# Query copies signalled in halves, and the token normalisation on ScalarE, in an eight-core transformer kernel

## The edit

The four query copies are signalled after the second and after the fourth, and the first exponential of the next tile stands between the halves on ScalarE. The first two score matmuls of a tile wait for the first half only. The token normalisation leaves VectorE for ScalarE, as an Identity activation with rstd as its scale and `mean_off` = -mean x rstd as its bias; GpSimd computes `mean_off` in one more operation. In ScalarE's list the normalisation of the tile three ahead stands before the query copies. The waits on the query copies elsewhere count two signals a tile.

```diff
+QPARTS = 2
...
-                nc.gpsimd.tensor_tensor(veps[tile.par][:], mv[tile.par][:, 1:2], lneps[:, 0:1], ALU.add).then_inc(s["veps_ready"], 1)
-                pool.wait_ge(s["veps_ready"], g.t + 1)
-                nc.gpsimd.tensor_tensor(rstd[tile.par][:], veps[tile.par][:], mhalf[:, 0:1], ALU.pow).then_inc(s["rstd_ready"], 1)
+                nc.gpsimd.tensor_tensor(veps[tile.par][:], mv[tile.par][:, 1:2], lneps[:, 0:1], ALU.add).then_inc(s["rstd_parts"], 1)
+                pool.wait_ge(s["rstd_parts"], 2 * g.t + 1)
+                later(pool, s["xn_ready"], g.t - 1)
+                nc.gpsimd.tensor_tensor(rstd[tile.par][:], veps[tile.par][:], mhalf[:, 0:1], ALU.pow).then_inc(s["rstd_parts"], 1)
+                pool.wait_ge(s["rstd_parts"], 2 * g.t + 2)
+                nc.gpsimd.tensor_scalar(mean_off[tile.par][:], mv[tile.par][:, 0:1], rstd[tile.par][:], -1.0, ALU.mult, ALU.mult)\
+                    .then_inc(s["rstd_ready"], 1)
...
+                def ln_apply(tile, l=l):
+
+                    g = tile + l * TILES
+                    act.wait_ge(s["rstd_ready"], g.t + 1)
+                    later(act, s["pre_done"], g.t - 1)
+                    nc.scalar.activation(xn[tile.par][:], X[:, tile.t, :], ACT.Identity, bias=mean_off[tile.par][:],
+                                         scale=rstd[tile.par][:]).then_inc(s["xn_ready"], 1)
+
...
-                def q_evac(tile, l=l):
+                def q_evac(tile, half, l=l):
...
-                    for q in range(QH):
+                    for q in range(QH // 2 * half, QH // 2 * (half + 1)):
...
+                    if has(tile + 3):
+                        ln_apply(tile + 3)
                     if has(tile + 2):
-                        q_evac(tile + 2)
+                        q_evac(tile + 2, 0)
+                    if has(tile + 1):
+                        exps(tile + 1, 0)
+                    if has(tile + 2):
+                        q_evac(tile + 2, 1)
                     if l == 0 and tile.t >= 2:
                         xrt_evac(tile.t - 2)
-                    if has(tile + 1):
-                        exps(tile + 1, 0)
                     if has(tile + 1):
                         exps(tile + 1, 1)
...
                     if q == 0:
-                        pe.wait_ge(s["q_evac"], g.t + 1)
                         pe.wait_ge(s["kbd_ready"], g.t + 1)
                     if q % 2 == 0:
+                        pe.wait_ge(s["q_evac"], QPARTS * g.t + b + 1)
...
-            def ln_apply(tile, l):
-
-                g = tile + l * TILES
-                dve.wait_ge(s["rstd_ready"], g.t + 1)
-                later(dve, s["pre_done"], g.t - 1)
-                nc.vector.tensor_scalar(xn[tile.par][:], X[:, tile.t, :], mv[tile.par][:, 0:1], rstd[tile.par][:],
-                                        ALU.subtract, ALU.mult).then_inc(s["xn_ready"], 1)
...
-                    if has(tile + 3):
-                        ln_apply(tile + 3, l)
```

More of the change, by code:

```diff
@@ L159, in build @@
         veps = [sb(f"veps{i}", [P, 1]) for i in range(2)]
-        rstd = [sb(f"rstd{i}", [P, 1]) for i in range(2)]
+        rstd, mean_off = ([sb(f"{n}{i}", [P, 1]) for i in range(2)] for n in ("rstd", "mean_off"))
         lneps = sb("lneps", [P, TILES])
@@ L378, in build @@
             "consts_set bo_scaled bo_added iota_set wva_set tanh_set "
-            "stats_ready statsp_ready mv_ready mvp_ready veps_ready vepsp_ready rstd_ready rstdp_ready xn_ready x_updated "
+            "stats_ready statsp_ready mv_ready mvp_ready rstd_parts vepsp_ready rstd_ready rstdp_ready xn_ready x_updated "
             "pre_done xk_evac v_proj v_evac v_rest ones_set q_done q_evac kbd_ready s_done smax_ready s_shifted e_ready "
@@ L773, in pt_evac @@
                                          ACT.Copy).then_inc(s["pt_evac"], 1)
+                ln_apply(Tile(0, 0))
+                ln_apply(Tile(0, 1))
                 xk_evac(Tile(0, 0))
-                q_evac(Tile(0, 0))
+                q_evac(Tile(0, 0), 0)
+                q_evac(Tile(0, 0), 1)
                 xk_evac(Tile(0, 1))
+                ln_apply(Tile(1, 0))
                 v_evac(Tile(0, 0))
-                q_evac(Tile(0, 1))
                 for b in range(NS):
+                    q_evac(Tile(0, 1), b)
                     exps(Tile(0, 0), b)
@@ L914, in pre @@
                     pe.wait_ge(s["xn_ready"], g.t + 1)
-                    later(pe, s["q_evac"], g.t)
+                    later(pe, s["q_evac"], QPARTS * g.t)
                     if l == 0:
@@ L925, in value_rows @@
                     g = tile + l * TILES
-                    pe.wait_ge(s["q_evac"], g.t + 1)
+                    pe.wait_ge(s["q_evac"], QPARTS * (g.t + 1))
                     if l == 0:
@@ L1030, in logits @@
                     pe.wait_ge(s["xrt_evac"], t + 1)
-                    later(pe, s["q_evac"], min(t + 5, TILES))
+                    later(pe, s["q_evac"], QPARTS * min(t + 5, TILES))
                     nc.tensor.matmul(LG_PS, xrT[t % 2], wr[:], start=True, stop=True).then_inc(s["lg_done"], 1)
@@ L1430, in _ @@
                     ln_mv(tile, l)
-                    ln_apply(tile, l)
                 v_rest(Tile(0, 0))
```

## What the kernel has to compute

```python
def _layernorm(x, axis=-1, eps=1e-05):
    m = jnp.mean(x, axis=axis, keepdims=True)
    v = jnp.var(x, axis=axis, keepdims=True)
    return (x - m) / jnp.sqrt(v + eps)
...
qh = (q @ Wq + bq).reshape(B, LQ, HEADS, D_K).transpose(0, 2, 1, 3)
scores = jnp.einsum('bhqd,bhkd->bhqk', qh, kh) * scale
attn = jax.nn.softmax(scores, axis=-1)
out = jnp.einsum('bhqk,bhkd->bhqd', attn, vh)
...
x = x + jnp.tanh(g_xattn[0]) * _L0_xattn_ref(_layernorm(x, axis=-1), ctx_512, ctx_512, ...)
```

## The kernel as it stood

| | us |
|---|---|
| median of three runs | 772.88 (770.8 to 776.75) |
| the profiled execution | 772.5 |
| its span on the slowest core | 770.6 |
| PE busy | 641.9 (83%) |
| DVE busy | 562.4 (73%) |
| ACT busy | 436.7 (57%) |
| POOL busy | 412.2 (53%) |

### Its profile

The page is one execution under the profiler, slowest core; times in us unless marked ns, Lnnn a source line. Parts: engine busy times, 40 slices in busy tenths (PEclk is TensorE's granted clock), DMA queues, the critical chain, the costliest instruction groups (busy, mean ns, idle before and its releaser), DMA issues.

```text
span 770.6 us, 20491 instructions; the slowest of 8 cores (734.8 to 770.6 us)
## 1 busy us (share of the span) xinstructions
PE 641.9 (83%) x6344; PEld 555.9 (72%) x6344; DVE 562.4 (73%) x2056; ACT 436.7 (57%) x1129; POOL 412.2 (53%) x666
## 2 busy tenths in 40 slices
PE   3999999999986069999995789999899999945757
PEld 3888787777765059999995577777777777733747
DVE  3788788788875456666663688888788887469993
ACT  2887787777763024444442577777777777212342
POOL 5334766766665655555552656677677653400603
PEclk9999999999996579999998799999999999956575
DMA  3122232320100012222231112222111100000000
GB/s 86 54 58 66 51 82 62 64 49 14 22 16 9 17 46 70 71 70 72 68 72 44 48 53 62 67 68 56 28 31 26 30 23 5 1 0 0 1 1 15
DMA packets 38397, 32.31 MB, mean 42 GB/s; under 512 B 8992, under 2 KB 32291, under 8 KB 38291
## 3 DMA queue, kind: packets, MB, share of 16 engines
q1 hardware_dynamic: 30928, 21.33, 10.9%
q0 software_dynamic: 6368, 8.89, 5.2%
q10 hardware_dynamic: 995, 0.77, 0.3%
HBM read 23.79 MB, written 7.18 MB: 40 GB/s over the span
## 4 chain that ended last, share of the span: by engine, by line
PE 55%; DVE 24%; issue 10%; ACT 6%; another core or an unknown queue 3%; DMA 2%; POOL 1%; DVEq 0%; ACTq 0%; SPq 0%; POOLq 0%
PE S L949 9%; PE S L1136 9%; PE B L1147 8%; DVE E L1383 5%; PE PT L966 4%; ACT G L741 4%; PE B L1004 3%; DVE mx L1372 3%; PE B L929 2%; PE B L996 2%; DVE xn L1314 2%; PE B L930 2%; PE B L920 2%; PE B L988 1%
## 5 line engine op out<-in xcount | busy, mean ns | idle before, releaser
L949 PE MATMUL S<-Kbd,G 128*128 128x308 f32 x512 | 163.9, 444 | 18.3 <-ACT G L741 16.1
L949 PEld LDWEIGHTS S<-Kbd,G 128*128 128x128 f32 x512 | 89.6, 195 | 43.9 <-ACT G L741 21.0
L741 ACT ACTIVATE G<-B,bq 32x128 f32<-32x128 f32 x256 | 91.9, 359 | 50.2 <-PE B L939 44.3
L771 ACT ACTIVATE PTs<-PT 128x512 f32<-128x512 f32 (+1 forms) x192 | 95.7, 525 | 29.7 <-PE PT L966 24.2
L1383 DVE TENSOR_TENSOR E<-S,mx 128x512 f32<-128x512 f32 (+1 forms) x256 | 108.4, 464 | 0.2
L616 POOL DMA_INDIRECT Xg<-x_rows,order x71 | 72.4, 1020 | 66.8 <-PE PT L1125 54.0
L1372 DVE TENSOR_REDUCE mx<-S 128x8 f32<-128x616 f32 x128 | 99.9, 780 | 9.6 <-PE S L949 7.6
L749 ACT ACTIVATE E<-E 128x616 f32<-128x616 f32 x128 | 86.5, 711 | 4.8 <-DVE E L1383 2.7
L575 POOL TENSOR_TENSOR Kbd<-XK,hmask 128x308 f32<-128x308 f32 x64 | 45.0, 703 | 76.9 <-ACT XK L722 76.4
L988 PE MATMUL B<-Vbd,PTs 128*64 128x18 f32 x2048 | 81.7, 211 | 3.6 <-issue 1.7
L988 PEld LDWEIGHTS B<-Vbd,PTs 128*64 128x64 f32 x2048 | 73.0, 139 | 13.0 <-issue 7.1
(11 more groups left out here) (230 smaller groups left out, 1297.6 us busy)
## 6 DMA issues: line engine op xcount, KB each, us to landing
y_rows<-ysb SPq DMA_DIRECT2D x71, 64.0 KB
w<-in_w SPq DMA_DIRECT2D x16, 256.0 KB
ctxT<-in_ctxT SPq DMA_DIRECT2D x64, 58.0 KB
X<-in_x SPq DMA_DIRECT2D x8, 256.0 KB, 4.1
x_rows<-shared SPq DMA_DIRECT2D x32, 64.0 KB, 2.0
Xg<-x_rows,order POOLq DMA_INDIRECT x71
id_rows<-ids,row_u POOLq DMA_INDIRECT x64
YG<-y_rows,slot_i POOLq DMA_INDIRECT x64
```

Source lines behind the costliest of these rows:

```text
L741: cp = nc.scalar.activation(QZ[tile.par][rows, q, :], B6[rows, 0:P], ACT.Identity, bias=bq[l][rows, 0:1])
L771: nc.scalar.activation(PTs[q][0:rows, 0:blocks, :], PTB[b][0:rows, 0:blocks * P].rearrange("p (h n) -> p h n", h=blocks), ACT.Copy).then_i ...
L949: mm = nc.tensor.matmul(SB[b][:, q % 2, 0:QH * LK], QZ[tile.par][:, q, :], Kbd[tile.par][:].rearrange("p h k -> p (h k)"), start=True, sto ...
```

## Forecast, written ahead of the run

TensorE was taken to set the pace in the two attention stages, about 460 us. Gains of 10 (query copies) + 8 (On) = 18 us, less some 2 us, gave 757 us, range 744 to 770 us.

## Timing with the edit

New time over old: 1.0198, so slower.

The kernel became slower: 787.1 us (median of 4 runs, 784.74 to 796.35) against 774.82 us for the kernel before in the same series, a ratio of 1.0198 with a 95% interval of 1.0153 to 1.0242. The profiled execution took 784.97 us; the span of its slowest core is 783.1 us. Medians here are of all executions, while ratios leave out those in which one die ran slower at a lower granted clock, so the two can differ a little.

A forecast was written before the change was run, and what follows sets the result against it.

The forecast's parts named there:

- some 2 us for GpSimd's and ScalarE's later starts elsewhere: Deduction from the 18 us gain, some 2 us, for GpSimd and ScalarE starting later elsewhere.
- half of the 17 us that TensorE waits for On comes back: Output transpose in both attention stages: 8 us counted as recovered, half because other work soon fills the gap.
- 10 us from the split, 16 us of waiting for the query copies less 6: Score matmuls over 64 steps: 16.1 us waiting for all four query copies, 6 counted as lost to ScalarE's added normalisation.
- in late steps of the first stage the split just gains nothing: Late first-stage step: first half of query copies at about 133.4, no earlier than the scores' present start at 133.26.
- The way to the other side: ScalarE waits for GpSimd's mean offset; query copies and exponentials 0.15 us later in all 64 steps: 782 us; slower, chance 0.08.

The follow-up runs named there:

- the move alone: Kernel after with the query copies unsplit, one signal, first exponential behind all four; ScalarE still normalises ahead of them with GpSimd's mean offset: 803.55 us.

## Afterwards

### Why the prediction was wrong

**The main cause.** GpSimd's mean offset, one operation of 0.26 us a step (0.36 with the wait for rstd), stands ahead of two things that the time depends on. ScalarE's normalisation needs its result, with the query copies behind it in ScalarE's list; and GpSimd's indirect DMAs and all that follows them stand behind it in GpSimd's list. With the mean offset left out of the whole change (the mean isn't subtracted then) and everything else kept, the ratio to the kernel before was 0.9952 instead of 1.0198: that one operation, with the wait ahead of it, is worth 2.5% of the time, 19 us.

**What each part costs.** In its place in GpSimd's list, with nobody reading it, the operation makes the kernel 1.03% slower, about 8 us. At the end of the list, behind the indirect DMAs, a like operation costs nothing (ratio 1.0001, 0.9979 to 1.0024). ScalarE's wait for it, ahead of the query copies, costs about as much again: with the normalisation moved behind the copies the ratio is 1.0093, so 1.05% less than in the whole change. The place alone costs nothing that can be seen: without the mean offset the normalisation ahead of the copies gave 0.9952, the split alone 0.9949. The two costs lie in different stages. From the first score matmul to the last, the first stage takes 220.3 us before and 221.2 in the whole change, but 216.1 with the normalisation behind the copies; the second takes 219.8 us before, 227.3 with the mean offset alone, 226.6 in the whole change and 228.6 with the normalisation behind the copies. Against that stands the split of the copies, which alone gives 0.51%, 4 us. What is left, 1.98 - 1.03 - 1.05 + 0.51 = 0.41% or 3 us, is no more than the intervals of these ratios leave open, and that the parts simply add up is an assumption. Part of it may be the start of the second stage, which isn't shown by a run: there ScalarE's list has the normalisations of two tiles ahead of the first tile's context copy (XK). The timeline of before and then of after, at the start of the second stage:

```profile
424.29 0.41 DVE L1314 TENSOR_SCALAR xn<-X,mv,rstd 128x128 f32<-128x128 f32 x1 [0.96 <-POOL rstd L537]
...
425.61 0.34 ACT L722 ACTIVATE XK<-B 128x205 f32<-128x205 f32 x1 [12.15 <-PE B L920]
```

```profile
427.11 0.49 ACT L734 ACTIVATE xn<-X,mean_off,rstd 128x128 f32<-128x128 f32 x1 [11.24 <-POOL mean_off L541]
...
430.81 0.49 ACT L734 ACTIVATE xn<-X,mean_off,rstd 128x128 f32<-128x128 f32 x1 [3.21 <-POOL mean_off L541]
431.21 0.32 ACT L727 ACTIVATE XK<-B 128x205 f32<-128x205 f32 x1
```

Before, the copy came 1.3 us after the start of the first tile's normalisation, now 4.1 us.

**Step that failed: "some 2 us for GpSimd's and ScalarE's later starts elsewhere".** This term was mis-sized by far. GpSimd's later start alone is 8 us. The prediction gives no row for the 2 us and doesn't ask what stands behind the operation in GpSimd's list. GpSimd is busy for only 53% of the span, and most of its idle time from 440 to 650 us comes ahead of the next block-diagonal keys, behind the indirect DMAs, where the operation would have been free:

```profile
L575 POOL TENSOR_TENSOR Kbd<-XK,hmask 128x308 f32<-128x308 f32 x29 | 20.3, 700 | 46.0 <-ACT XK L722 46.0
```

**Step that failed: half of the 17 us that TensorE waits for On comes back, because VectorE's normalisation ahead of it goes.** In the first stage it came back (4.0 to 0.1 us in 60 to 240 us). In the second it went the other way, 11.0 to 22.3 us in 440 to 650 us. Even without the mean offset nothing came back there: this wait was 18.6 us with VectorE normalising (the split alone) and 18.6 with ScalarE normalising (the whole change without the mean offset). There the normalisation filled a time in which VectorE waits for something else on the cores that set the time. The timeline of before, 538 to 542 us, and of after, 533 to 538 us:

```profile
539.17 0.60 PE L988 MATMUL B<-Vbd,PTs 128*64 128x18 f32 x16
539.75 0.95 POOL L586 DMA_INDIRECT YG<-y_rows,slot_i  x1 [0.27 <-issue]
540.04 1.30 PE L949 MATMUL S<-Kbd,G 128*128 128x308 f32 x4 [0.27 <-ACT G L741]
540.08 0.70 DVE L1314 TENSOR_SCALAR xn<-X,mv,rstd 128x128 f32<-128x128 f32 x1
541.60 0.26 DVE L1400 RECIPROCAL rden<-B 128x16 f32<-128x16 f32 x1 [0.82 <-remote]
```

```profile
533.88 0.60 PE L1009 MATMUL B<-Vbd,PTs 128*64 128x18 f32 x16
534.51 1.27 PE L970 MATMUL S<-Kbd,G 128*128 128x308 f32 x4
534.74 0.96 POOL L591 DMA_INDIRECT YG<-y_rows,slot_i  x1 [0.27 <-issue]
536.54 0.26 DVE L1413 RECIPROCAL rden<-B 128x16 f32<-128x16 f32 x1 [1.49 <-remote]
536.89 0.28 DVE L1420 TENSOR_TENSOR On<-B,rden 128x128 f32<-128x128 f32 x1
537.23 0.33 PE L1017 MATMUL B<-ident,On 128*128 128x128 f32 x1 [1.01 <-DVE On L1420]
```

The reciprocal needs only the value matmuls, which end at 539.77 and 534.48. It starts 1.83 and 2.06 us later, although VectorE is free from 540.78 and 535.05 on. In both it starts 0.9 and 0.84 us after the end of GpSimd's second indirect DMA (540.70 and 535.70). That DMA begins 0.29 us before the scores in the kernel before and 0.23 us after them in the one after. The other steps say the same: in all 26 that the trace of before has between 440 and 620 us, the reciprocal starts 0.82 to 0.97 us after the end of the last indirect DMA ahead of it, while its distance from the value matmuls varies from 0.93 to 2.29 us. The median of that distance is 1.82 us before, 2.09 with the mean offset alone, and 1.83 with the like operation at the end of GpSimd's list (slowest core of each). So On follows GpSimd's list here, and a later mean offset makes it later, by 0.27 us a step. The kernel before had 20.9 us of idle time of VectorE ahead of the reciprocal in 440 to 650 us, 19.7 of them "remote", and the prediction did not ask what ended it.

**Step that failed: 10 us from the split, 16 us of waiting for the query copies less 6.** The mechanism was right: with the split alone, the scores' wait in 440 to 650 us fell from 8.1 to 0.0 us. But the gain was 4 us (ratio 0.9949): in the same stretch the wait for On grew from 11.0 to 18.6 us. The two waits lie one behind the other in a step whose end is set elsewhere, and were added as if each could be had by itself.

**Step that failed: in late steps of the first stage the split just gains nothing.** For one such step the prediction had the first half of the copies ready at about 133.4, against a start of the scores at 133.26 us before, so it counted the split's gain there as nothing and no loss. The normalisation took 0.49 us, not the 0.3 us estimated from ScalarE's copies of a 32-row block, and there was a loss instead: in 60 to 240 us TensorE's idle time before the scores went from 5.4 to 9.9 us. The Trainium skill states in "ScalarE: Activation LUTs", section "What ACT_TABLE_LOAD costs", that an activation with immediate scale and bias takes 186 ns plus 0.833 ns an element and each per-partition pointer operand about 93 ns more; for two pointers and 128 elements that is an estimate of 479 ns. The trace has 493 ns.

**What was right.** The way to the other side was named: ScalarE, in order, waits for GpSimd's mean offset. It was priced at 0.15 us a step, 9.6 us in all, and measured about 8; the chance for slower was put at only 0.08. That its 782 us lies near the measured 787.1 is in part luck, as GpSimd's later indirect DMAs, the other half of the loss, are not in it. With the move alone, without the split that hides part of the wait, the kernel took 803.55 us, 30.9 more than before or 0.48 us in each of 64 steps; that holds GpSimd's 8 us too.

### What to carry to other kernels

Ask of a new operation not whether its engine has idle time, but what stands behind it in that engine's list: the same 0.3 us a step cost 8 us in all ahead of the indirect DMAs and nothing at the end of the list. An instruction that waits for a late result belongs behind the work that is ready: that was worth 8 us here. A long idle stretch with an unclear releaser ("remote") on the path has to be explained before anything next to it is counted as a gain. Waits that follow one another in one step's loop are not summed; the largest gain is what is left when the next limit takes over.

### What was not expected of the hardware

Eight cores that run the same program at like granted clocks (0.912 to 0.920) differ by up to 36 us before, and they differ by die (medians 740.2 and 764.8 us). In the second stage of the kernel before, from 440 to 620 us, VectorE waits 0.0 us ahead of the reciprocal on core 0 of the quicker die; on core 5 of the slower it waits 20.9 us in 440 to 650 us. In the kernel after, the wait from 440 to 620 us is 0.0 us on core 5, now of the quicker die. The two groups of 0.0 us:

```profile
L1400 DVE RECIPROCAL rden<-B 128x16 f32<-128x16 f32 x28 | 7.0, 251 | 0.0
```

```profile
L1413 DVE RECIPROCAL rden<-B 128x16 f32<-128x16 f32 x27 | 6.0, 224 | 0.0
```

In the trace's semaphore events of the slower die, the last signal of the value matmuls ahead of the reciprocal stands behind the modelled end of the matmul by 1.80 us in the median of before (core 5) and about 2.1 us of after (core 3), between 440 and 620 us, and often several of these signals come together. On the quicker die the median is 0.02 us in both. So the delay seems to be in the signal and not in VectorE. That it goes with the time of GpSimd's indirect DMAs is seen in the steps above; but the quicker die has the same DMAs and no such delay. Why a die has it wasn't settled, and neither was which of the operations behind the mean offset in GpSimd's list carries the 8 us.

VectorE's normalisation took 320 ns on the mean in the first stage and 502 ns in the second; with the mean offset added on GpSimd, which shifts its DMAs, it took 371 ns in the second. The Trainium skill says in "SBUF — State Buffer", section "Who interferes with whom", that a `tensor_scalar` on VectorE can run in a mode that takes the port pair which it shares with GpSimd, that it holds the pair for the whole instruction or waits for it, and that the order of issue decides which of the two is blocked. The three means agree with that and don't prove it.
